# A four-layer message-passing network on one core: table stores on ACT's queue, split stage barriers, layer-norm sums gathered by tile, and staged weights loaded while the edges end

## The chip, the core and the metric

The kernel runs on one core of a Trainium2 chip. A core has five engines, each with its own instruction stream: PE (matrix multiply), DVE (vector), ACT (activation functions), POOL (general purpose; here it also issues all gathers and scatters by index) and SP (it only issues transfers). They meet through semaphores. The metric is the time of one launch in microseconds on the device; lower is better. "Clock" below is the granted clock of PE in the profile's rows, 1.00 for 2.4 GHz and 0.50 for 1.2 GHz.

## What is computed

Four graph layers run one after the other on 6250 nodes of 160 features and 100,000 edges:

```python
def _layernorm(x, axis=-1, eps=1e-05):
    m = jnp.mean(x, axis=axis, keepdims=True)
    v = jnp.var(x, axis=axis, keepdims=True)
    return (x - m) / jnp.sqrt(v + eps)
...
    h = jnp.maximum(_layernorm(x, axis=-1), 0.0)
    x = x + _L0_gnn_ref(h, node_vec1, edge_attr_16, edge_attr_4, src, dst, ...)
    # the same with layers 1, 2 and 3, each with weights and edge features of its own
```

Each layer mixes the normed node features by small matrices (64x64 for the scalars, 32x32 for each of three vector components), gathers the mixed features of one end of every edge, makes edge weights by a small network from the edge's features, multiplies, sums the products by the other end of the edge, mixes the sums again and adds the result to x. Layers 0, 1 and 3 sum by `dst`, layer 2 sums by `src`; so layer 2 needs the edges in another order, `rows_by_src`.

## The kernel before

The nodes are 49 tiles of 128 (NT), and x stays on chip. A layer has five parts, divided by barriers. `stage(e, n)` (L305) lets an engine drain, raise `stage_end` and wait until all five have.

- *Transition.* POOL zeroes the regions of the weights (L724), SP loads them (L546), DVE scales them (L1523 to L1531), PE composes two of L1's (L1100, L1104). The layer norm is made for all tiles together: DVE sums (L1487) and subtracts the mean (L1517), ACT squares (L874), DVE sums the squares (L1581), ACT takes the root (L883). PE then spins (L1083: matmuls of no use, that keep its clock) and all meet at stage 1.
- *Pre.* For each tile ACT norms (L893), PE turns the tile (L1114, L1115), DVE copies it out (L1595, L1596), PE mixes (L1133) and spins, DVE (L1605, L1608, L1610, in L1 with ACT's L899) writes the result into one of two `u` buffers, sets up the sums of the tile (L1613, L1615), and SP stores it to the table in memory (L558; in L2 also the skip part, L560). A `u` buffer is written again once its store has landed. Stage 2.
- *Edges.* 52 iterations of 8 pairs of edge tiles. SP loads rows (L602, L606) into a ring of four slots, POOL gathers table rows (L759, L771), the others compute; PE adds into the sums by L1223. The first three iterations are "mixed" and take tiles one by one. The last loads are a tail after the loop. Stage 3.
- *Post.* For each tile ACT (L1040; POOL's L809 in L2) takes the sums, PE turns and mixes (L1276 to L1297), DVE copies (L1759, L1760), and `result` (L1768 to L1786) adds to x. Stage 4.

Besides, the edges must be brought into `rows_by_src` before L2. That is done in 49 payload rounds: SP loads edge features into a ring of four slots (L527, L529) once the slot is `sent`, and POOL sends each slot with four indirect DMAs (L703), 16 a round. 26 rounds lie in the edges of L0 and L1, 4 and 5 in their post stages, 1 and 1 in the transitions ("gap") to L1 and L2, 8 and 4 in the pre stages of L1 and L2 (the last round has two sends fewer). The order of all this is written out by hand; a queue works in order, so a transfer stands behind whatever its engine waits for.

## Time and profile before

The median of three runs is 7086.35 us (7085.12 to 7111.7). The profiled execution took 7085.37 us, its span is 7082.8 us.

| | busy us | share of the span |
|---|---|---|
| PE matmul | 5460.5 | 77% |
| PE weight load | 3318.4 | 47% |
| DVE | 5731.4 | 81% |
| ACT | 3725.0 | 53% |
| POOL | 4823.1 | 68% |

The stages by the timeline, in us from the span's start:

| layer | transition | pre | edges | post |
|---|---|---|---|---|
| 0 | | 0 to 1067 (with the index work) | to 2401 | to 2487 |
| 1 | 2487 to 2522 | to 2724 | to 4063 | to 4172 |
| 2 | 4172 to 4206 | to 4331 | to 5679 | to 5802 |
| 3 | 5802 to 5837 | to 5912 | to 7001 | to 7083 |

How to read the rows further below: a row of the timeline has the start, the duration, the engine (SPq and the like are an engine's queue of transfers; their duration is that of the issue), the line of the kernel, and the names written and read; in brackets the engine's idle time ahead of it and what ended it. "x4" joins repeated instructions. Everything is from one execution.

### The profile page before, as it was taken

What the parts mean: (1) busy time and instruction counts of PE and PEld (TensorE: products, weight loads), DVE (VectorE), ACT (ScalarE), POOL (GpSimd) and SP (SyncE); (2) the same over time, 40 slices, a digit from 0 to 9 for tenths busy, and PEclk for the clock granted to TensorE, in tenths of its full rate; (3) what the DMA queues carried; (4) which work ended last, traced back from release to release, by engine and by line L of the source; (5) the groups of instructions that cost most, each with busy time, mean ns of one, the idle gap of its engine ahead of it and who ended that gap; (6) DMA issues with size and microseconds to landing.
All of it is one profiled execution on the core that took longest, in us unless ns stands there. A gap on an engine that the chain in (4) does not pass through costs nothing.

```text
span 7082.8 us, 135895 instructions
## 1 busy us (share of the span) xinstructions
PE 5460.5 (77%) x22427; PEld 3318.4 (47%) x22427; DVE 5731.4 (81%) x16680; ACT 3725.0 (53%) x12652; POOL 4823.1 (68%) x4986
## 2 busy tenths in 40 slices
PE   0000236669999977778999977899999977999999
PEld 0000113334555645445777764344444465666667
DVE  9996525559999844557999964899999977999998
ACT  1000112225566522335666633799999924888886
POOL 5777777777777775777777773566666623777774
PEclk9999998889999966779999986999999999999999
DMA  9111113223333322222333322223323212333332
GB/s 339 31 33 34 37 33 68 68 68 79 82 82 82 70 66 62 68 69 73 81 81 81 78 72 68 60 79 79 79 78 79 78 30 54 80 82 82 82 82 66
DMA packets 777677, 529.94 MB, mean 75 GB/s; under 512 B 527980, under 2 KB 705188, under 8 KB 777494
## 3 DMA queue, kind: packets, MB, share of 16 engines
q0 software_dynamic: 210272, 318.16, 17.6%
q1 hardware_dynamic: 552374, 196.04, 11.1%
q10 hardware_dynamic: 14976, 15.18, 0.7%
q14 instruction: 42, 0.34, 0.0%
q8 instruction: 13, 0.21, 0.0%
HBM read 408.67 MB, written 117.02 MB: 74 GB/s over the span
## 4 chain that ended last, share of the span: by engine, by line
PE 34%; POOL 26%; issue 24%; DVE 8%; ACT 3%; DMA 1%; POOLq 1%; DVEq 1%; SPq 1%; PEldq 1%; ACTq 0%; PEld 0%
PE bank L1223 16%; POOL rows_by_dst L678 11%; POOL arena L759 8%; POOL rows_by_src L703 7%; PE bank L1198 3%; PE bank L1133 3%; PE bank L1211 2%; ACT arena L1003 2%; PE bank L1180 2%; PE bank L1176 2%; PE bank L1161 1%; PE bank L1083 1%; DVE arena L1655 1%; DVE arena L1645 1%; DVE arena L1651 1%
## 5 line engine op out<-in xcount | busy, mean ns | idle before, releaser
L759 POOL DMA_INDIRECT arena<-node_table,arena x2502 | 2387.7, 954 | 903.6 <-issue 805.3
L1223 PE MATMUL bank<-arena 128*128 128x384 f32 (+2 forms) x6656 | 2775.5, 541 | 265.8 <-DVE arena L1665 162.4
L1223 PEld LDWEIGHTS bank<-arena 128*128 128x128 f32 x6656 | 1218.6, 197 | 1317.5 <-issue 620.1
L965 ACT ACTIVATE arena<-arena 128x160 f32<-128x160 f32 x2502 | 929.3, 419 | 1103.9 <-DMA arena<-node_table,arena 1100.2
L771 POOL DMA_INDIRECT arena<-node_table,arena x836 | 826.7, 989 | 536.0 <-issue 247.3
L992 ACT ACTIVATE arena<-arena 128x64 f32<-128x64 f32 x3336 | 926.5, 338 | 325.9 <-DVE arena L1649 325.2
L703 POOL DMA_INDIRECT rows_by_src<-arena x782 | 779.6, 997 | 296.3 <-issue 257.3
L678 POOL DMA_INDIRECT rows_by_dst<-arena x780 | 767.7, 984 | 283.7 <-issue 283.7
L1708 DVE TENSOR_TENSOR arena<-arena,bank 128x384 f32 (+2 forms) x1568 | 896.0, 571 | 31.6 <-DVE arena L1708 30.0
L1645 DVE TENSOR_TENSOR arena<-arena 128x192 f32<-128x192 f32 x1251 | 442.5, 354 | 502.3 <-DMA arena<-node_table,arena 494.5
L1201 PE MATMUL bank<-arena 128*128 128x384 f32 x1668 | 703.8, 504 | 0.0
L1003 ACT ACTIVATE arena<-arena 128x64 f32<-128x64 f32 x2508 | 619.5, 336 | 0.9 <-DVE arena L1684 0.2
L1659 DVE TENSOR_TENSOR arena<-arena 128x256 f32<-128x256 f32 x1251 | 516.3, 413 | 0.0
L1114 PE MATMUL bank<-arena 128*96 128x128 f32 x196 | 71.4, 364 | 544.9 <-ACT arena L893 544.9
L938 ACT ACTIVATE arena<-bank 74x256 f32<-74x256 f32 (+1 forms) x840 | 355.4, 423 | 228.0 <-PE bank L1165 112.5
L1665 DVE TENSOR_TENSOR arena<-arena 128x256 f32<-128x256 f32 (+1 forms) x1251 | 469.1, 375 | 0.0
L1651 DVE TENSOR_REDUCE arena<-arena 128x64 f32<-128x192 f32 x1251 | 454.2, 363 | 0.0
L1655 DVE TENSOR_TENSOR arena<-bank,arena 128x192 f32<-128x192 f32 x1251 | 432.8, 346 | 0.0
L838 ACT ACTIVATE arena<-arena 128x30 int32 (+1 forms) x26 | 5.9, 228 | 761.0 <-DMA rows_by_dst<-arena 738.2
L1649 DVE TENSOR_TENSOR arena<-bank,arena 128x128 f32<-128x128 f32 x1251 | 356.8, 285 | 35.7 <-PE bank L1201 19.2
L1183 PE MATMUL bank<-arena 74*128 74x256 f32 x840 | 273.9, 408 | 123.2 <-ACT arena L938 121.3
L1198 PE MATMUL bank<-arena 100*128 100x192 f32 x1668 | 361.1, 341 | 0.0
(214 smaller groups left out, 8974.2 us busy)
## 6 DMA issues: line engine op xcount, KB each, us to landing
arena<-node_table,arena POOLq DMA_INDIRECT x3338
arena<-rows_by_dst SPq DMA_DIRECT2D x1188, 40.0 KB
rows_by_src<-arena SPq DMA_DIRECT2D x30, 994.0 KB, 28.7
arena<-rows_by_src SPq DMA_DIRECT2D x396, 71.0 KB
arena<-in_edge_attr_dram SPq DMA_DIRECT2D x195, 128.0 KB
rows_by_dst<-arena SPq DMA_DIRECT2D x16, 1020.0 KB, 16.5
node_table<-arena SPq DMA_DIRECT2D x196, 80.0 KB
rows_by_dst<-arena POOLq DMA_INDIRECT x782, 2.1
```

The lines of the kernel that those rows point to most:

```text
L678: pool.indirect_dma_start(out=rows_d, out_offset=bass.IndirectOffsetOnAxis(ap=adr[s][:, j:j + 1], axis=0), in_=pay_d[s][:, j, :], in_offse ...
L703: pool.indirect_dma_start(out=rows_s, out_offset=bass.IndirectOffsetOnAxis(ap=pay_s[s].bitcast(I32)[0:n, j, w:w + 1], axis=0), in_=pay_s[s ...
L759: pool.indirect_dma_start(out=b["gath"][s][:, g, :], out_offset=None, in_=table, in_offset=bass.IndirectOffsetOnAxis(ap=b["rows"][q].bitca ...
L771: pool.indirect_dma_start(out=b["gath"][q][:, u, :], out_offset=None, in_=table, in_offset=bass.IndirectOffsetOnAxis(ap=b["rows"][q].bitca ...
L965: ins = act.activation(b["E0"][gs][:, g, :], b["gath"][gs][:, g, :], ACT.Copy, scale=b["rows"][q][:, 2 * (n % 2) + g, sh:sh + 1])
L992: ins = act.activation(b["X"][s][:, g, v:v + 64], b["X"][s][:, g, c["xw"] - 64:c["xw"]], ACT.Copy, scale=b["rows"][q][:, 2 * (n % 2) + g, ...
L1003: ins = act.activation(X[:, u, v:v + 64], X[:, u, c["xw"] - 64:c["xw"]], ACT.Copy, scale=b["rows"][q][:, u, sh:sh + 1])
L1198: ins = pe.matmul(bank[:, 2 + s, wn * g:wn * g + wn], b["hT"][par][0:100, 2 * rp + g, :], b["w2"][0:100, :], start=True, stop=True)
L1201: ins = pe.matmul(bank[:, 2 + s, 0:2 * wn], b["hT"][par][:, rp, :], b["w2"], start=True, stop=True)
L1223: ins = pe.matmul(to, b["S"][s][:, u, :], b["X"][s][:, u, 0:c["aw"]], start=mixed or g == 0, stop=mixed or g == 1)
L1651: dve.tensor_reduce(dot, esh.rearrange("p g m v -> p g v m"), AX_X, ALU.add).then_inc(dot_step, 1)
L1708: dve.tensor_tensor(a, a, sum_bank(L, s), ALU.add).then_inc(summed, 1)
```

## The change

1. The stores of the pre stage in L1 to L3 are issued by ACT, each after the norm of the tile three further on; SP keeps those of L0.
2. `stage` is split into `ended` (drain and signal) and `all_ended` (wait). POOL signals stage 3 before its post sends, and stage 1 before the gap and pre sends, which now form one run of 144 (L1) or 78 (L2). SP does likewise with the payload loads.
3. The whole-array passes of the layer norm in L1 to L3 are gone. DVE's last operation of a tile in the post stage also writes the tile's sum (`accum_out`), ACT's new `squares` the sum of squares.
4. The weights that need scaling are "staged": their region lies at a fixed place, POOL zeroes it early (after stage 2 of the layer before, for L3 after stage 3), and SP loads L1's and L2's at the end of the edges of the layer before, ahead of the tail row loads, L3's between the skip fetches of L2's post stage. The other ("direct") weights keep their place.
5. PE spins with 12 calls instead of 9, at once when the transition begins.

```diff
+        def ended(e):
+            e.drain().then_inc(stage_end, 1)
+        def all_ended(e, n):
+            e.wait_ge(stage_end, ENGINES * n)
         def stage(e, n):
-            e.drain().then_inc(stage_end, 1)
-            e.wait_ge(stage_end, ENGINES * n)
+            ended(e)
+            all_ended(e, n)
...
 # SP, the transition
+                    ended(sp)
+                    if L in (1, 2):
+                        load_rounds(first_round(L - 1, "gap") + 1, IN_GAP[L - 1] + IN_PRE[L - 1] - (0 if L == 1 else 1))
+                    all_ended(sp, stage_of(L, 1))
...
 # SP, the end of the edges
+                if L < 2:
+                    sp.wait_ge(stage_zero, L + 1)
+                    load_staged(L + 1, 0, 99)
                 for s in range(2):
                     rows_free(unit_base(L) + QUADS + s + 5 if L == 2 else unit_base(L) + 2 * (QUADS + s) + 2)
                     for v in range(2):
                         load_pair(s, v, 2 * PAIRS + 4 * s + 2 * v)
                 if L < 2:
                     load_round(first_round(L, "post"))
-                stage(sp, stage_of(L, 3))
+                ended(sp)
                 if L < 2:
                     load_rounds(first_round(L, "post") + 1, IN_POST[L])
+                all_ended(sp, stage_of(L, 3))
...
 # SP, L2's post stage
+                    sp.wait_ge(stage_zero, 3)
+                    for t in range(6):
+                        load_staged(3, 3 * t, 3)
+                        fetch(t + 2, t % 2, t + 1)
...
 # POOL
+                    ended(pool)
                     if L < 3:
                         send_rounds(first_round(L - 1, "gap"), IN_GAP[L - 1])
-                    stage(pool, stage_of(L, 1))
+                        send_rounds(first_round(L, "pre"), IN_PRE[L - 1])
+                    all_ended(pool, stage_of(L, 1))
                     if L == 3:
                         pool.memset(b["agg"], 0.0)
-                    if L < 3:
-                        send_rounds(first_round(L, "pre"), IN_PRE[L - 1])
...
                 stage(pool, stage_of(L, 2))
+                if L < 2:
+                    pool.memset(B[L + 1]["ws"], 0.0).then_inc(stage_zero, 1)
...
-                stage(pool, stage_of(L, 3))
+                ended(pool)
                 if L < 2:
                     send_rounds(first_round(L, "post"), IN_POST[L])
+                all_ended(pool, stage_of(L, 3))
+                if L == 2:
+                    pool.memset(B[3]["ws"], 0.0).then_inc(stage_zero, 1)
...
 # ACT, the transition
-                if L:
-                    act.wait_ge(ln_a, 2 * L - 1)
-                    act.activation(sq, sq, ACT.Square).then_inc(ln_b, 1)
-                    act.wait_ge(ln_a, 2 * L)
...
-                act.activation(ln_rstd, ln_sq, ACT.Sqrt, bias=eps, scale=1.0 / D).then_inc(ln_b, 1)
+                act.activation(ln_rstd, ln_sq, ACT.Sqrt, bias=eps, scale=1.0 / D if L == 0 else 1.0 / D ** 3).then_inc(ln_root, 1)
...
 # ACT, the pre stage of L1 to L3
+                    def store(t, s):
+                        act.wait_ge(u_ready, t + (NB + 3))
+                        act.dma_start(table[bass.ds(t * P, P), :], b["u"][s][:, 0:D]).then_inc(table_out[s], 16)
+                        if L == 2:
+                            act.dma_start(skip_dram[bass.ds(t * P, P), :], b["u"][s][:, 160:352]).then_inc(table_out[s], 16)
...
+                    with act.Fori(1, NT // 2 - 1) as i:
                         for s in range(2):
                             normed(i * 2 + (s + 2), s, i * 2 + (NB + s + 3))
                             if L == 1:
                                 second(i * 2 + s, s, i * 2 + (NB + s + 1))
+                            store(i * 2 + (s - 1), 1 - s)
...
 # ACT, the post stages of L0 to L2
+                def squares(t, s):
+                    act.wait_ge(node_x, t + (NB + 3))
+                    act.wait_ge(squared, t + (NB + 1))
+                    act.activation(b["h"][s], x_tile(t), ACT.Square, bias=arena_col(ln_sum_off, t), scale=-float(D),
+                                   accum_out=arena_col(ln_sq_off, t)).then_inc(squared, 1)
...
 # PE
+                if L:
+                    spin(2, 12)
...
                 if L:
-                    pe.wait_ge(ln_b, 2 * L)
-                    spin(2, 9)
                     stage(pe, stage_of(L, 1))
...
 # DVE, the transition and the last operation of result
-                    means()
-                    dve.tensor_tensor(sq3d, x, mean_of(0, NT), ALU.add).then_inc(ln_a, 1)
+                    dve.tensor_scalar(ln_mean, ln_sum, -1.0 / D, None, ALU.mult)
...
-                if L:
-                    dve.wait_ge(ln_b, 2 * L)
-                    dve.tensor_reduce(ln_sq, sq3d, AX_X, ALU.add).then_inc(ln_a, 1)
...
+                sum_of = lambda t: dict(accum_out=arena_col(ln_sum_off, t)) if L < 3 else {}
...
-                        dve.tensor_tensor(xt, xt, u[:, 192:352], ALU.add).then_inc(node_x, 1)
+                        dve.scalar_tensor_tensor(out=xt, in0=u[:, 192:352], scalar=1.0, in1=xt, op0=ALU.mult, op1=ALU.add, **sum_of(t)).then_inc(node_x, 1)
```

First, SP's queue in the loop of L1's pre stage before: L558 are the table stores, L527 and L529 the two loads of a payload slot, with the semaphore that each waits for.

```order
L558 ISA [waits u_ready]
L558 DMA node_table<-arena 128x160
L520 ISA
L527 ISA [waits sent0]
L527 DMA arena<-in_edge_attr_dram 128x4x64
L529 ISA
L529 DMA arena<-arena 128x4x8
L557 REGISTER_ALU
L558 ISA [waits u_ready]
L558 DMA node_table<-arena 128x160
```

ACT's instructions for one tile of the same loop now: the norm L903, the second half of a mixed tile L909, and the store L934. What moved is the store, from behind a wait for `sent` to behind the waits for `hT_ready` and `f_ready`.

```order
L902 REGISTER_ALU
L903 ISA [waits hT_ready]
L903 ISA
L903 ACTIVATE arena<-arena 128x160
L909 ISA [waits f_ready]
L909 ACTIVATE arena<-bank,arena 128x320
L934 ISA [waits u_ready]
L934 DMA node_table<-arena 128x160
```

Second, POOL from the transition to L1 on, before: memsets, the gap round's loop, and then the wait for the stage.

```order
L724 MEMSET arena 128x960
L710 UNCONDITIONAL_BRANCH
L703 DMA rows_by_src<-arena 107520x71 [waits payload_in0]
L703 DMA rows_by_src<-arena 107520x71 x3
...
L710 REGISTER_ALU
L710 COMPARE_AND_BRANCH
L710 UNCONDITIONAL_BRANCH [waits stage_end]
```

And now, the same place:

```order
L732 MEMSET arena 128x960
L718 UNCONDITIONAL_BRANCH
L711 DMA rows_by_src<-arena 107520x71 [waits payload_in0]
L711 DMA rows_by_src<-arena 107520x71 x3
...
L718 REGISTER_ALU
L718 COMPARE_AND_BRANCH
L718 UNCONDITIONAL_BRANCH
L718 ISA
L711 DMA rows_by_src<-arena 107520x71 [waits payload_in0]
...
L758 MEMSET arena 128x1280 [waits stage_end]
```

The wait for `stage_end` between the two loops of sends has gone behind the second; between them nothing waits but for payload.

Third, SP at the end of L0's edges, where before the tail row loads (L602) came straight after the loop; now (L560 are staged weights, L603 the tail row loads):

```order
L630 COMPARE_AND_BRANCH
L560 DMA arena<-in_L_gnn_Ws_l_a_dram 64x64 [waits stage_zero]
L560 DMA arena<-in_L_gnn_Ws_sc_a_dram 64x64
...
L560 DMA arena<-in_L_gnn_Wv_l_a_dram 32x32 x3
...
L560 DMA arena<-in_L_gnn_Wv_l_dram 96x32
L603 DMA arena<-rows_by_dst 128x80 [waits copies_done,x_ready]
L603 DMA arena<-rows_by_dst 128x80
```

22 weight loads stand ahead of the four row loads there, 13 in L1.

## Rows read from the trace of the kernel before

**Rows 1.** Timeline, POOL and SP's queue (SPq), transition and pre of L1.

```profile
2487.73 3.08 POOL L724 MEMSET arena<- 128x200 f32 x6 [5.40 <-POOLq L307]
...
2497.29 8.15 POOL L703 DMA_INDIRECT rows_by_src<-arena  x1 [0.30 <-issue]
...
2694.14 0.96 POOL L703 DMA_INDIRECT rows_by_src<-arena  x1 [4.32 <-DMA arena<-arena]
...
2724.63 7.44 SPq L606 DMA_DIRECT2D arena<-rows_by_dst  x7
...
2730.79 0.97 POOL L759 DMA_INDIRECT arena<-node_table,arena  x1 [26.80 <-issue]
```

**Rows 2.** Groups of instructions in 2487 to 2522 (busy us, mean ns | idle before).

```profile
L1517 DVE TENSOR_TENSOR arena<-arena 128x7840 f32<-128x7840 f32 x1 | 8.3, 8324 | 0.0
L1487 DVE TENSOR_REDUCE arena<-arena 128x49 f32<-128x7840 f32 x1 | 8.3, 8321 | 12.3 <-POOLq L307 12.3
L874 ACT ACTIVATE arena<-arena 128x7840 f32<-128x7840 f32 x1 | 6.7, 6737 | 34.4 <-DVE arena L1517 34.4
```

**Rows 3.** Windows of the pre stages: PE, PEld, DVE, ACT, POOL, clock, DMA, GB/s.

```profile
2522.00:2566.00 44.00, 41.87 (x197) 27.84 (x196) 23.28 (x74) 17.32 (x35) 32.81 (x34) 1.00 0.30 73
2650.00:2700.00 50.00, 50.00 (x132) 31.75 (x131) 16.79 (x53) 10.96 (x22) 27.24 (x29) 0.50 0.24 58
4206.00:4235.00 29.00, 26.81 (x164) 20.41 (x164) 18.61 (x62) 9.66 (x19) 21.54 (x22) 1.00 0.49 135
4240.00:4331.00 91.00, 88.68 (x308) 68.33 (x307) 41.10 (x124) 14.55 (x28) 35.15 (x36) 0.50 0.31 90
```

**Rows 4.** Timeline, SP's queue and DVE, where the clock falls in L1's pre.

```profile
2566.68 1.03 SPq L558 DMA_DIRECT2D node_table<-arena  x2
...
2568.58 0.55 DVE L1605 SCALAR_TENSOR_TENSOR arena<-bank,arena 128x320 f32<-128x320 f32 x1 [6.47 <-DMA node_table<-arena]
```

**Rows 5.** Timeline, POOL from L1's post stage to L2's first gather.

```profile
4064.57 1.00 POOL L703 DMA_INDIRECT rows_by_src<-arena  x1 [10.20 <-issue]
...
4172.64 2.78 POOL L724 MEMSET arena<- 128x64 f32 x7 [6.70 <-POOLq L307]
...
4338.43 0.99 POOL L771 DMA_INDIRECT arena<-node_table,arena  x1 [39.30 <-issue]
```

**Rows 6.** Groups: L2's post stage with the transition behind it; PE's spin there.

```profile
L1786 DVE TENSOR_TENSOR arena<-arena 128x160 f32 (+1 forms) x49 | 16.2, 330 | 7.4 <-DVE arena L1783 7.4
...
L1083 PE MATMUL bank<-arena 128*128 128x512 f32 x18 | 10.3, 739 | 25.5 <-ACT arena L874 25.5
```

**Rows 7.** Groups of the whole span; last, one line's durations (ns, min/median/max).

```profile
L1411 DVE TENSOR_SCALAR_CACHE_REDUCE arena<-arena 128x784 f32<-128x784 f32 x73 | 69.5, 1027 | 0.3 <-DVE arena L1404 0.3
...
L1411 DVE DVE_READ_ACCUMULATOR arena<-arena (+1 forms) x73 | 6.2, 84 | 0.0
L857 ACT ACTIVATION_READ_ACCUMULATOR arena<-arena 128x1 f32 x26 | 5.0, 194 | 0.0
L1770 DVE SCALAR_TENSOR_TENSOR arena<-bank,arena 128x160 f32 (+1 forms) x98 | 37.6, 384 | 15.3 <-DVE arena L1768 14.8 <-issue 0.5
L893 ACT ACTIVATE arena<-arena 128x160 f32 (+1 forms) x196 | 100.4, 518 | 194.2 <-PE bank L1115 177.5 <-issue 11.2 <-PEq L307 4.8
...
L826 ACTq DMA_DIRECT2D arena<-in_edge_attr_dram x104: 347/353/1233, 3.6 to 910.3; - x104
```

**Rows 8.** Timeline: tail of L0's edges on SP and PE; L1's weight loads.

```profile
2379.74 5.83 SPq L602 DMA_DIRECT2D arena<-rows_by_dst  x4
...
2386.18 0.38 PE L1165 MATMUL bank<-arena 128*74 128x128 f32 x2
...
2490.88 0.55 SPq L546 DMA_DIRECT2D arena<-in_L_gnn_Ws_l_a_dram  x1
...
2503.99 1.11 SPq L546 DMA_DIRECT2D arena<-in_L_gnn_W_fc_dram  x3
```

**Rows 9.** Windows of L2's edges, columns as in rows 3.

```profile
4342.00:4500.00 158.00, 102.67 (x324) 46.55 (x324) 93.94 (x223) 74.48 (x296) 63.62 (x65) 0.77 0.21 48
4500.00:4700.00 200.00, 193.22 (x800) 88.17 (x799) 194.26 (x498) 183.63 (x729) 127.05 (x128) 1.00 0.29 76
```

## What the change does to the time: the prediction

> **What bounds the kernel now.** The page's totals (DVE 81%, PE 77%, POOL 68% busy) name no single engine, so I went by stage. First the timeline of POOL from the end of layer 0's post stage to layer 1's first gather, with SP's row that releases it: the time of a transition plus a pre stage is the distance from the first memset L724 to the first gather, 2487.73 to 2730.79, 243.1 us, and between the last row load SP issues and that gather lie 6.2 us [rows 1]. Second the groups of instructions in the transition: DVE sits idle 12.3 us for POOL's queue to run dry, then makes a whole-array sum of 8.3 us; ACT has waited 34.4 us when its square of 6.7 us begins, and the other two whole-array passes of DVE, L1517 and L1581, stand around it (8.3 us each, the same 128x7840 elements) [rows 2]. Third the windows of the pre stages: PE is the busy engine, at the full clock first and at half of it later, in both L1 and L2 [rows 3]. Fourth what ran ahead of the fall: DVE's L1605 waited 6.47 us for a table store that SP issued only at 2566.68, behind payload loads whose ring slot was not free [rows 4].
>
> A matmul count stands for a tile: 12 of them a tile in L1 (turns 2, mix 8, spin 2), 10 in L2. So L1's pre runs at 44 x 12 / 197 = 2.68 us a tile at the full clock (2.4 GHz) and 50 x 12 / 132 = 4.55 us at the half one (1.2 GHz), L2's at 29 x 10 / 164 = 1.77 and 91 x 10 / 308 = 2.95 us [rows 3]. By the Trainium skill, TensorE: Matmul & The Clock Gate, Part 1, the throttled state is the default and recent activity of the array releases it. Our rows show the half that speaks for this change (the fall after an idle wait) and not the other: in 2650 to 2700 PE is busy 50.00 of 50 us at 0.50, and stays there. By the page a second fall would be given back almost at once; by the row it is kept until the stage ends. The sum below needs neither.
>
> **The change part by part.** *Transition and pre of L1.* POOL no longer waits for everybody between its gap sends and its pre sends, so 16 + 128 = 144 sends follow the memsets. A send is 0.96 us with 0.30 us before it, 1.265 us [rows 1]: 182.2 us. The six memsets of 3.08 us lose the 1280-column one (its share by columns 1.2 us): 1.9. Drain, about 1. From the last send to the end of the stage POOL's queue takes 5.4 us more, the wait that stands before the memsets of before, and then 6.2 to the gather [rows 1]. Together 196.7 against 243.1: **-46 us**. What could be later than POOL: PE now spins 24 matmuls at once (18 take 10.3 us [rows 6], so 13.7), then the offset transposes and DVE's scaling, some 4; 49 tiles at 2.68 are 131; 150 of 190 us, so PE is hidden as long as the clock holds. The payload waits (4.32 us at 2694.14 [rows 1]) go, because SP loads payload with nothing of the stores between. The 8.15 us send stands beside DVE's whole-array add, which goes too.
>
> *Transition and pre of L2.* The same with 78 sends: before, 4172.64 to 4338.43 is 165.8 us [rows 5]. After: memsets 1.7, drain 1, 98.7, 5.4, 6.2: 113. **-53 us.** PE: 13.7 + 1 + 49 x 1.77 = 101.5, then the last stores, against 107 up to the stage's end: hidden, but by 3 us only.
>
> *Stores on ACT.* Two issues a tile in L2. ACT's DMA issues in layer 0 take 0.353 us at the median and 1.233 at most, its norm 0.518 a tile [rows 7]. At the median 1.22 us a tile, under PE's 1.77; at the maximum 2.98. I take the median, since SP's issues of the same store are 1.03 us for two [rows 4]. The buffer of two tiles comes back earlier than on SP, which is what keeps PE from idling.
>
> *The norm's sums in the post stages.* DVE's last operation of a tile gets an accumulator: a read of 0.084 us, plus what the scalar form costs over the plain one, 0.384 against 0.330 [rows 6, 7]: 0.14 us, ends 0 and, from the accumulating 128x784 pass (1.027 us, so 0.21 for 160 columns, all of it taken as extra) 0.29. ACT's squares are 0.518 + 0.194 = 0.71 us a tile [rows 7] on an engine with room; they show only at the end, 0.7. L0's post stage is DVE's: 49 x 0.14 = 6.9 longer, but DVE was done 12.3 us ahead of POOL's queue [rows 2]. L1's post stage is POOL's: 80 sends after a wait of 10.20 us [rows 5], of which the drain takes about 5.4; starting them early gives **-4 us**. L2's has no sends, so 6.9 + 0.7 count in full, and the memset of the weight region adds 1.2 ahead of it: **+9**.
>
> By the Trainium skill, Vector Engine (DVE) Microarchitecture Reference, section 7, a scalar-tensor-tensor with two non-bf16 SBUF sources "halves throughput", and L1's and L2's new form has two such sources. No row here has that form (L1770 reads one from a bank). If it held, the 0.330 us would double and L2's post stage be 16 us longer, the time 6988.
>
> *Weights loaded as the edges end.* SP puts 22 loads, 2490.88 to 2505.10, 14.2 us by the rows less the three direct ones: 13.1 [rows 8], ahead of the tail row loads of L0. Those stood behind 2379.74, and PE wants the first at about 2386.18 [rows 8]; 13.1 later, with landing, they are there at 2391.6: +5.4 on the edges, ends 0 and 13. Together with the post stage's 7.6 that is 13, the same as the 12.3 us of cover (and POOL's sends now start without waiting for the edges to end), so nothing is taken for it; without the cover it is 5. In L1 the 13 loads take 7.5 us and land before they are missed. 0.
>
> *Transition of L2 to L3.* PE waited 25.5 us and spun 10.3 [rows 6]; the spin alone, 13.7, and the stage's end, some 14.5, stay of 35: **-20**, which with the +9 above makes **-11**.
>
> Sum: -46 - 4 - 53 - 11 = -114. The profiled execution took 7085.37 us (span 7082.8 and 2.6 around it), 1 us under the median of the runs, so 6971.4; against the median 6972. **Forecast 6972 us**, own range 6955 to 6992 from the ends of the terms (accumulator -7 to +7, tail load +8, drains 4 each way).
>
> **The rivals.**
> *B, the clock falls again in a pre stage.* PE in L2 has 3 us of slack; a fall after 16 tiles, as before, gives 14.7 + 16 x 1.77 + 33 x 2.95 = 140 against 107: +33, time 7005. In L1 a fall after 17 tiles gives 18 + 17 x 2.68 + 32 x 4.55 = 209 against 190: +19, with both 7024. For: it fell in both before. Against: each fall followed waits for a store behind SP's payload loads [rows 4], and these go. Chance 0.20. (By the page's release rule the fall would cost a few us and B end near 6975.)
> *C, ACT's queue becomes the bound in L2's pre.* At the maximum issue 2.98 us a tile: 14.7 + 146 = 161, +54, 7026; a table store behind ACT's wait for the next norm also delays the two-tile buffer, and then PE idles. Against: only a few of 104 issues are that long. 0.08.
> *D, slower.* Place: the edges of L2. In the mixed iterations PE runs 324 matmuls in 158 us at 0.77, then 800 in 200 at 1.00 [rows 9]; a quad has 24, so 11.7 and 6.0 us a quad. If PE, entering with another phase, is not given its clock back after them (rows 3 show 0.50 kept through a busy stretch), each quad costs 5.7 us more. From 20 quads the gain of 114 is gone, from 26 (149 us) the kernel is over 0.5% slower; at 40 quads 7086 + 114 = 7200, at 26 it is 7121. Against: the granted clock is 1.00 from 4500 on although PE idles a third of the stretch ahead. 0.04.
> *E, the gain is half hidden.* Sends lengthen beside DVE's copies of the pre stage, or the edges stay late where they began late: one of 8.15 us [rows 1] in every 23 of the 222 sends would give back 9.7 x 7.2 = 70, time 7042. 0.06. No change at all (some other engine ends both stages): 0.03.
>
> **How the numbers follow.** Forecast 0.59, B 0.20, C 0.08, E 0.06, no change 0.03, D 0.04. The range 6945 to 7026 holds the forecast's own, B and most of C. What a measurement here can tell from no change is 0.5%, 35 us: faster by more than that is all but the last two, 0.93; within 0.03; slower 0.04.
>
> **What would show it.** In the profile of the changed kernel: 144 sends in one row with 0.30 us between them from about 2491, the first gather of L1 near 2684, of L2 some 100 us earlier than 4338; no whole-array DVE or ACT pass; the granted clock 1.00 to the end of both pre stages; DVE's waits for node_table gone, ACT's store issues near 0.35 us. The forecast is wrong if the clock rows show 0.50 in a pre stage, if the sends are not back to back, if PE's last mix comes after POOL's last send, or if the edges of L2 and L3 (1348 and 1089 us before, by the stage table) change their length.

## The result, and the profile after

The changed kernel takes 7047.05 us (median of 10 runs, 7029.62 to 7060.62) against 7098.48 us for the kernel before in the same series; the ratio is 0.9929, 95% interval 0.9911 to 0.9947. It is faster, by 0.7% and not by the 1.6% forecast, and 7047 lies above the range. (The ten runs of the kernel before lie in two groups, five from 7077 to 7087 us and five at 7110 to 7112, for a reason that no profile shows.) The profiled execution took 7027.07 us, span 7024.9, that is 57.9 us less than the span before.

Where the 57.9 us come from can be read off POOL's timeline alone, since each transition begins with a memset and each pre stage ends with a first gather. After the change (start, duration, engine, line, and in brackets the idle time ahead and its releaser):

```profile
2488.20 2.02 POOL L732 MEMSET arena<- 128x200 f32 x5 [5.40 <-POOLq L310]
...
2672.60 1.05 POOL L711 DMA_INDIRECT rows_by_src<-arena  x1 [0.30 <-issue]
2733.12 1.16 POOL L758 MEMSET arena<- 128x1280 f32 x1 [59.47 <-SPq L310]
2740.34 0.98 POOL L769 DMA_INDIRECT arena<-node_table,arena  x1 [6.05 <-issue]
...
4180.14 1.71 POOL L732 MEMSET arena<- 128x64 f32 x6 [6.70 <-POOLq L310]
...
4297.64 0.99 POOL L781 DMA_INDIRECT arena<-node_table,arena  x1 [14.67 <-issue]
...
5767.48 1.57 POOL L732 MEMSET arena<- 128x128 f32 x6 [10.59 <-ACTq L310]
5779.83 15.78 POOL L752 MEMSET arena<- 128x18816 f32 x1 [10.78 <-PEq L310]
```

These answer to [rows 1] and [rows 5]. Cut into pieces between such rows, in us:

| piece | before | after | moved | predicted |
|---|---|---|---|---|
| start to L1's first memset | 2487.7 | 2488.2 | +0.5 | 0 |
| L1 transition and pre, to the first gather | 243.1 | 252.1 | +9.1 | -46 |
| L1 edges and post | 1441.9 | 1439.8 | -2.1 | -4 |
| L2 transition and pre | 165.8 | 117.5 | -48.3 | -53 |
| L2 edges and post | 1464.1 | 1469.8 | +5.8 | +9 |
| L3 transition, to the memset L752 | 34.3 | 12.4 | -22.0 | -20 |
| the rest | 1246.0 | 1245.1 | -0.9 | 0 |

One piece is off, by 55 us, and it is the whole miss of this execution; the median of the runs is another 20 us higher, which no profile shows. POOL did its part: its last send ends at 2673.65, and then it waits 59.47 us for the others. The windows of L1's pre stage, columns as in [rows 3], say who:

```profile
2488.00:2500.00 12.00, 11.85 (x24) 5.25 (x25) 1.27 (x9) 0.34 (x1) 8.73 (x12) 0.87 0.17 39
2500.00:2506.00 6.00, 2.37 (x17) 1.54 (x15) 2.91 (x15) 1.22 (x3) 4.68 (x5) 0.90 0.24 55
2506.00:2560.00 54.00, 53.78 (x141) 34.20 (x140) 18.11 (x59) 11.64 (x23) 40.89 (x44) 0.50 0.31 72
2560.00:2620.00 60.00, 60.00 (x158) 38.00 (x157) 20.53 (x65) 13.62 (x26) 45.67 (x48) 0.50 0.32 75
2620.00:2680.00 60.00, 60.00 (x158) 38.18 (x158) 20.43 (x65) 13.62 (x26) 40.83 (x43) 0.50 0.31 73
```

The granted clock is 0.50 from the first tile to the last, and PE busy without a break. By the count of matmuls a tile costs 60 x 12 / 158 = 4.56 us, and 49 of them last longer than 144 sends. PE's timeline shows what stands in front of the fall:

```profile
2488.15 12.06 PE L1128 MATMUL bank<-arena 128*128 128x512 f32 x24 [6.91 <-POOLq L310]
2500.05 0.50 PE L1147 MATMUL bank<-arena 96*96 96x96 f32 x4
2501.19 0.86 PE L1151 MATMUL bank<-arena 96*96 96x64 f32 x8 [0.65 <-DVE arena L1602]
2505.04 0.42 PE L1159 MATMUL bank<-arena 128*96 128x128 f32 x1 [2.98 <-ACT arena L903]
```

The change put the spin ahead of the offset transposes; behind it come two short bursts, then 2.98 us of nothing while DVE scales and the stage closes. The first turn, 0.42 us instead of the 0.27 to 0.29 of the full clock, already runs at the half one. In the kernel before, the spin stood behind them and ended 0.72 us ahead of the first turn:

```profile
2511.49 10.60 PE L1083 MATMUL bank<-arena 128*128 128x512 f32 x18 [1.58 <-ACT arena L874]
2522.82 0.29 PE L1114 MATMUL bank<-arena 128*96 128x128 f32 x1 [0.72 <-ACT arena L893]
```

### The profile page after: what moved, and what is told of

Its sections match the earlier page's. It is cut to its first block and busy times, and to the rows that moved or that the text cites. A ratio compares the mean times of both kernels' runs of the same rounds, so it can differ in the third digit from the quotient of the medians.

```text
span 7024.9 us, 136944 instructions
## 1 busy us (share of the span) xinstructions
PE 5448.0 (78%) x22445; PEld 3286.2 (47%) x22445; DVE 5647.5 (80%) x16818; ACT 3776.7 (54%) x12943; POOL 4802.8 (68%) x4986
## 5 line engine op out<-in xcount | busy, mean ns | idle before, releaser
L1268 PE MATMUL bank<-arena 128*128 128x384 f32 (+2 forms) x6656 | 2804.9, 546 | 325.8 <-DVE arena L1706 222.0
L711 POOL DMA_INDIRECT rows_by_src<-arena x782 | 764.6, 978 | 255.7 <-issue 253.5
L1246 PE MATMUL bank<-arena 128*128 128x384 f32 x1668 | 686.3, 493 | 0.0
L1690 DVE TENSOR_TENSOR arena<-bank,arena 128x128 f32<-128x128 f32 x1251 | 356.5, 285 | 46.7 <-PE bank L1246 28.6
L1695 DVE TENSOR_TENSOR arena<-bank,arena 128x128 f32<-128x128 f32 x1251 | 351.0, 281 | 0.0
```

The source lines that it names most:

```text
L711: pool.indirect_dma_start(out=rows_s, out_offset=bass.IndirectOffsetOnAxis(ap=pay_s[s].bitcast(I32)[0:n, j, w:w + 1], axis=0), in_=pay_s[s ...
L1246: ins = pe.matmul(bank[:, 2 + s, 0:2 * wn], b["hT"][par][:, rp, :], b["w2"], start=True, stop=True)
L1268: ins = pe.matmul(to, b["S"][s][:, u, :], b["X"][s][:, u, 0:c["aw"]], start=mixed or g == 0, stop=mixed or g == 1)
```

## The experiments

Two theories. *Gap:* L1's clock was lost in that light stretch, and what brings the rest of the gain is a clock kept through the pre stages. *Stage:* the fall belongs to the pre stage itself (it fell there before as well), wherever the spin stands. Each experiment is told with the distance from first memset to first gather, L1 and L2; for the changed kernel these are 252.1 and 117.5 us. Unless said, ratios are to the kernel before in the same series.

**1. The spin behind the transposes (e1_spin_behind).**

```diff
-                if L:
+                if L > 1:
                     spin(2, 12)
...
                     ins.then_inc(offsets_done, 1)   # behind L1's offset matmuls
+                    spin(2, 12)
```

> The changed kernel with PE's spin of the transition to L1 moved from ahead of the offset transposes and matmuls to behind them, so that it ends where the pre stage begins. Gap theory (between 2500 and 2505 us PE had 2.4 us of work, the granted clock fell at 2506, and it is not given back while the pre stage runs): the clock is 1.00 in L1's pre, a tile takes 2.6 to 2.7 us instead of 4.60, POOL's last send ends the stage, L1's first gather comes near 2685 instead of 2740, and the time falls by 50 to 56 us against the changed kernel. Rival (the fall belongs to the pre stage itself, as it fell there in the kernel before too, at 2566): the first tiles are at 1.00, later ones at 0.50, the first gather comes between 2700 and 2725, and 15 to 40 us are gained. Second rival (the clock is low for a reason that the spin doesn't touch): no change.

6969.25 us, ratio 0.9859 (0.9829 to 0.989); four runs, 6968.18 to 6996.12. L1 195.0, L2 117.7 us. The windows of L1's pre:

```profile
2505.00:2560.00 55.00, 53.98 (x256) 36.47 (x256) 31.99 (x104) 22.66 (x44) 41.87 (x44) 1.00 0.37 87
2560.00:2620.00 60.00, 60.00 (x287) 40.91 (x285) 37.02 (x120) 24.76 (x48) 45.38 (x48) 1.00 0.38 90
```

and POOL is the one that ends the stage:

```profile
2675.78 1.17 POOL L758 MEMSET arena<- 128x1280 f32 x1 [3.44 <-POOLq L310]
2682.80 0.98 POOL L769 DMA_INDIRECT arena<-node_table,arena  x1 [5.86 <-issue]
```

287 matmuls in 60 us against 158. The prediction's sum for this piece was 196.7. Moving one call gives back 57 us: the gap theory holds for L1, and the stage theory falls there, since the clock is 1.00 to PE's last tile. For L2 it does not fall. In this same execution L2's clock went inside the pre stage, at 4206, behind a pause of PE of 0.95 us; a turn then takes 0.42 us instead of 0.27:

```profile
4204.13 1.21 PE L1179 MATMUL bank<-arena 96*128 96x192 f32 x6 [0.95 <-DVE arena L1638]
4207.43 0.42 PE L1160 MATMUL bank<-arena 128*96 128x128 f32 x1
```

So few tiles were left that PE ended near 4230, under the end of POOL's queue, and nothing shows in L2's 117.7.

**2. A spin on both sides (e2_spin_both).** The changed kernel with `spin(2, 6)` added behind the offset matmuls.

> The changed kernel with its spin where it is and a second one, half as long, behind the offset matmuls of L1. Gap theory: the light stretch between the two is 2 us or less and the second spin covers DVE's scaling, so the clock stays or is back at 1.00 when the pre stage begins; PE comes to stage 1 some 6 us later, which POOL's 144 sends hide; time as e1 within 5 us. Rival (falls within the pre stage): as in e1. If e1 gains and e2 does not, it is the light work ahead of the spin that counts, not the one behind it.

6983.22 us, ratio 0.9876 (0.9844 to 0.9908), runs from 6970.57 to 7004.62; L1 194.9, L2 118.6, the clock 1.00 in L1's pre. In the profiled execution (6971.25) the spin ahead of the transposes does no harm and no good once one stands behind them, again 0.72 us ahead of the first turn. The median missed the expectation of 5 us: it is 14 above the first experiment's, from two runs at 6995 and 7005 whose profiles weren't taken; the intervals overlap.

**3. L2's spin cut short (e3_l2_short_spin).** `spin(2, 2 if L == 2 else 12)`.

> The changed kernel with 2 spin calls instead of 12 in the transition to L2, so that PE is idle for some microseconds ahead of L2's pre. Gap theory: the clock is 0.50 in L2's pre from the start, a tile takes 2.9 us, PE ends the stage at 14 + 49 x 2.9 = 150 us behind the transition's start instead of POOL at 107: the first gather of L2 35 to 45 us later, and the time up by as much. Rival (a gap of that size does nothing where the pre stage itself is undisturbed): the clock starts low, rises within some microseconds, and the time is the same within 8 us.

7067.78 us, ratio 0.9984 (0.9974 to 0.9993), L1 252.1 as before it, L2 157.3: 39.8 us more. The ratios say the same (0.9984 against 0.9929 is 39 us of 7085). The plain times don't, since the kernel before took 7082 us in this series and 7098 in that of the changed kernel. The window shows the half clock within the stage, again without a pause of PE (the first turn, at 4186.65, is still at the full one, 2.55 us behind the short spin):

```profile
4200.00:4260.00 60.00, 60.00 (x209) 46.52 (x209) 27.42 (x83) 10.92 (x21) 45.67 (x48) 0.50 0.47 121
```

So it is the same mechanism, switched on in the other layer, at the price that rival B had put on it (+33) within 7 us.

**4. POOL's barriers whole again (e4_pool_unsplit).** `stage(pool, ...)` between the gap and pre sends, and ahead of the post sends.

> The changed kernel with POOL's barriers as before: stage 3 whole ahead of the post sends, stage 1 whole between the gap sends and the pre sends. By my sum the unsplit barrier costs in L2: the gap's 16 sends and the drain of 5.4 us end 28 us behind the transition's start, the pre sends follow, and the drain is paid twice: stage end at 1.7 + 1 + 20 + 5.4 + 62 x 1.265 + 5.4 = 112 against 107, PE 28 + 49 x 1.6 = 107 and the last stores: 6 to 10 us slower in L2. Rival (the split is what brought L2's 48 us): 25 us or more slower. In L1, where PE at half clock ends the stage, PE starts 14 us later and the stage ends 14 later unless the clock comes out otherwise: together 15 to 30 us slower than the changed kernel. If PE is idle for the gap's sends in L2, its clock falls there as well, and another 40 us are added.

7098.08 us, ratio 1.0023 (1.0011 to 1.0035). L1 259.9, L2 175.9: +58 in L2, the case named last in the expectation. PE's spin is over while POOL still sends the gap's round, and the clock is gone:

```profile
4190.00:4220.00 30.00, 14.90 (x30) 6.51 (x30) 4.02 (x20) 2.21 (x5) 18.24 (x24) 0.67 0.21 46
4220.00:4260.00 40.00, 40.00 (x141) 30.91 (x139) 18.28 (x54) 6.76 (x13) 30.55 (x32) 0.50 0.43 114
```

An early spin with whole barriers is slower than the kernel before. How much of L2's gain is the split itself can't be read from this run, since the clock went with it.

**5. The stores back on SP (e5_sp_stores),** from the first experiment's kernel.

```diff
-                        load_rounds(first_round(L - 1, "gap") + 1, IN_GAP[L - 1] + IN_PRE[L - 1] - (0 if L == 1 else 1))
+                        load_rounds(first_round(L - 1, "gap") + 1, IN_GAP[L - 1])
...
+                    with sp.Fori(0, n - 2) as k:
+                        stores_and_round(k, k + r0 + 1)   # SP's queue as in the kernel before
...
```

ACT's own stores are taken out.

> e1_spin_behind with the table and skip stores of L1 to L3 back on SP's queue, interleaved with the payload loads as in the kernel before. Clock theory (a store behind a payload load makes PE idle for about 5 us, the clock falls and stays low till the pre stage ends): L1's clock falls to 0.50 some 40 us into the pre stage and its first gather comes at 2700 to 2720 instead of 2683; in L2 the same, first gather 25 to 35 us later: 6969 + 45 to 65 = 7014 to 7034 us. Rival (the spin's place was all; the stores on SP only cost their waits, which POOL's sends hide): at most 10 us slower than e1.

7063.04 us, ratio 0.997 (0.9952 to 0.9987). L1 238.0 (+43), L2 168.1 (+50), more than the 45 to 65 expected for both. A mean of 0.78 in the first 56 us means that the clock was gone some 30 us into the stage, not 40:

```profile
2504.00:2560.00 56.00, 50.48 (x186) 32.14 (x185) 22.71 (x74) 15.45 (x32) 42.59 (x45) 0.78 0.33 79
2560.00:2580.00 20.00, 20.00 (x54) 12.70 (x53) 7.25 (x23) 4.67 (x10) 15.12 (x17) 0.50 0.28 68
```

The rival (the stores cost only their waits) is out: 93 us hang on whether a store may stand behind a payload load. In L1 the row ahead of the fall is PE's mix at 2537.84, which waited 4.21 us; DVE had waited 5.75 us for a table store.

**6. The whole-array norm passes back (e6_whole_norm),** from the same kernel, spin behind ACT's square.

```diff
-                    dve.tensor_scalar(ln_mean, ln_sum, -1.0 / D, None, ALU.mult)
+                    means()
+                    dve.tensor_tensor(sq3d, x, mean_of(0, NT), ALU.add).then_inc(ln_a, 1)
...
+                    dve.wait_ge(ln_b, L)
+                    dve.tensor_reduce(ln_sq, sq3d, AX_X, ALU.add).then_inc(ln_a, 1)
...
```

ACT squares the whole array again, and `squares` and `sum_of` do nothing.

> e1_spin_behind with the layer norm's sums made by whole-array passes in the transitions again (DVE 8.3 + 8.3 + 8.3 us, ACT 6.7 us), nothing gathered in the post stages, and PE's spin (9 calls) behind ACT's square as before. By my terms: transition of L2 to L3 +20, its post stage -4 to -9, L1 hidden behind POOL's sends unless one of them stands beside a whole-array pass (7 us, seen twice before), L2 35 + 49 x 1.6 + 3 = 116 against 107, +9, or +14 with such a send: together 20 to 40 us slower, 6990 to 7010. Rival (the sums gathered by tile bring nothing, POOL hides the passes in every layer): within 5 us, since the accumulators' cost comes back.

The profiled execution took 7001.86 us (span 6999.6, +33.6): L1 202.7 (+7.7, one send again stands beside a whole-array pass), L2 126.7 (+9.0), L2's post stage 3.8 us shorter, the transition to L3 34.8 against 12.3 (+22.5). In this execution all terms are as expected. The other three runs took 7031 to 7051, so the median, 7035.92 (0.9937, 0.9913 to 0.996), is 34 above the profile and outside the 6990 to 7010 expected; what they lost wasn't seen.

**7. The staged weights loaded at the transition (e7_weights_at_transition),** from the same kernel.

```diff
-                if L == 0:
-                    load_staged(0, 0, 99)
+                if L:
+                    sp.wait_ge(stage_zero, L)
+                load_staged(L, 0, 99)
...
```

The loads at the end of the edges and in L2's post stage are gone.

> e1_spin_behind with the staged weights loaded by SP when the transition begins, as before (their region is still zeroed early). By my sum SP's 13.1 us in L1 and 7.5 in L2 delay DVE's scaling and with it stage 1, but POOL's sends end both stages: 0 there, if PE's clock holds over the gap that comes behind its spin in L2; L0's edges end up to 4 us earlier (a gather waited 3.43 us for the tail rows); L3's 10 us are half hidden by the spin of 12 us: +3. Sum 0 to +5, 6969 to 6975. Rival (clock again): in L2 PE is idle for some 5 us between its spin and the pre stage, the clock falls and the first gather comes 40 us later: 7005 to 7015; the spin in L1 stands behind the transposes, which wait for the weights, so L1 keeps its clock in both.

7014.86 us, ratio 0.9898 (0.9878 to 0.9918), +46. L0's end 3.2 us earlier, L1 195.0 (0), the transition to L3 13.5 (+1.2), and L2 166.0, +48: the rival. The load itself is hidden; the wait it makes between the spin and the pre stage isn't. That wait is only 1.61 us, where the expectation had some 5 and the kernel before has 0.72:

```profile
4134.23 0.29 PE L1153 MATMUL bank<-arena 128*96 128x128 f32 x1 [1.61 <-ACT arena L896]
```

The first turn is still at the full clock; then it falls:

```profile
4119.00:4133.00 14.00, 13.28 (x24) 5.52 (x24) 2.64 (x15) 0.34 (x1) 10.12 (x15) 0.79 0.17 40
4133.00:4140.00 7.00, 5.48 (x20) 3.95 (x20) 2.88 (x10) 2.38 (x5) 5.17 (x7) 0.65 0.39 83
4140.00:4260.00 120.00, 120.00 (x418) 92.79 (x417) 55.26 (x167) 21.32 (x41) 62.14 (x64) 0.50 0.36 98
```

**8. A shorter spin ahead of L3 (e8_l3_spin6).** `spin(2, 12 if L == 2 else 6)`.

> e1_spin_behind with 6 spin calls instead of 12 in the transition to L3, where no sends wait. DVE is done some 5.7 us before PE's spin ends, so stage 1 comes 5 us earlier. If the clock holds over the pre stage: 4 to 6 us faster, 6964. Rival: the shorter spin leaves the clock at 0.50 when the pre stage begins, and 49 tiles at about 2.5 us instead of 1.49 make it 40 to 50 us slower.

Both happened. Six runs: one of 6964.05, four of 7020.98 to 7021.99, one of 7058.16; median 7021.4, ratio 0.9903 (0.9867 to 0.9939). The transition to L3 is 7.2 us instead of 12.3, as expected, and in the profiled execution (7021.32) L3's pre ran at half the clock from its second tile on:

```profile
5708.00:5716.00 8.00, 7.28 (x14) 2.95 (x14) 2.54 (x15) 2.46 (x4) 2.38 (x7) 0.79 0.02 5
5716.00:5850.00 134.00, 131.62 (x390) 91.88 (x388) 66.44 (x196) 24.37 (x48) 14.93 (x1) 0.51 0.10 30
```

The pause ahead of the first turn is the usual 0.72 us here; only the spin ahead of it is shorter:

```profile
5707.95 7.11 PE L1128 MATMUL bank<-arena 128*128 128x512 f32 x12 [2.24 <-ACTq L310]
5715.79 0.29 PE L1160 MATMUL bank<-arena 128*96 128x128 f32 x1 [0.72 <-ACT arena L903]
```

By its time, the run of 6964.05 kept the clock that the profiled one lost, so one program does both (the run itself wasn't profiled). Saving five microseconds left five of six runs 52 us or more above the first experiment.

**9. The stores alone on ACT (e9_stores_alone),** all else as in the kernel before.

```diff
-                    with sp.Fori(0, n - 2) as k:
-                        stores_and_round(k, k + r0 + 1)
+                    with sp.Fori(r0, r0 + whole) as r:
+                        load_round(r)
...
+                            store(i * 2 + (s - 1), 1 - s)   # in ACT's loop, as in the change
```

> The kernel before with one part of the change: the stores of L1 to L3 on ACT's queue, SP left with the payload loads; barriers, norm passes, weights and the spin (9 calls, behind ACT's square and the transposes) as before. Clock theory (what took the clock in both pre stages before was PE idling for a store queued behind a payload load): 1.00 through both pre stages. L1: sends from 2523, 128 x 1.265 + 5.4 + 6.2 put the first gather at 2697 instead of 2731, -34; L2: sends from 4207 less 34, 62 x 1.265 + 11.6, or PE's 49 x 1.57 and the stores: 90 to 95 us behind 4207 against 131.5, -38. Together about -72, 7010 to 7020, that is more than the whole change brought. Rival (the parts need each other; alone the stores bring their waits of 5 to 10 us a stage only): 7060 to 7075.

7046.33 us, ratio 0.992 (0.989 to 0.9951), five runs from 7014.95 to 7062.44. L1 207.8, -35.3 against -34 expected, with the clock at 1.00 through all of it. L2 175.1, +9 against -38: in the profiled execution its clock fell some 20 us into the stage.

```profile
4176.00:4190.00 14.00, 14.00 (x88) 11.01 (x88) 8.77 (x29) 3.35 (x8) 10.65 (x12) 1.00 0.49 134
4190.00:4200.00 10.00, 9.05 (x35) 6.47 (x34) 6.46 (x20) 2.56 (x5) 7.56 (x9) 0.64 0.53 141
4200.00:4300.00 100.00, 100.00 (x348) 77.39 (x348) 45.45 (x138) 17.68 (x34) 41.56 (x43) 0.50 0.31 89
```

The theory behind the expectation, that the clock goes only where a store stands behind a payload load, doesn't cover this fall. What the trace shows ahead of it is one issue of a skip store on ACT's queue of 1.30 us (the median is 0.35), a norm that starts late behind it, and two pauses of PE of half a microsecond:

```profile
4188.08 1.30 ACTq L910 DMA_DIRECT2D node_skip<-arena  x1
4189.96 0.52 ACT L877 ACTIVATE arena<-arena 128x160 f32 x1 [2.03 <-issue]
4190.53 0.31 PE L1113 MATMUL bank<-arena 128*96 128x128 f32 x1 [0.45 <-ACT arena L877]
4191.45 1.20 PE L1132 MATMUL bank<-arena 96*128 96x192 f32 x6 [0.50 <-DVE arena L1595]
4192.95 0.42 PE L1113 MATMUL bank<-arena 128*96 128x128 f32 x1
```

The fastest run, 7014.95, is where the expectation put the kernel with both clocks kept. One part of the change brings in the median what the whole of it does.

**10. A wider spin behind each tile (e10_wide_tile_spin).** The changed kernel, spin of the transition left where it loses the clock, with `SPIN_PRE = {1: 512, ...}` for 256.

> The changed kernel (spin of the transition ahead of the transposes, clock lost at 2506) with the spin call behind each tile of L1's pre twice as wide, 512 columns instead of 256. If longer dense matmuls in the stage give the clock back: a tile costs 2.6 + 0.5 = 3.2 us at 1.00, 49 of them 157, POOL's 195 to the first gather hide it, and L1's first gather comes near 2690 instead of 2740: -45. If the clock stays at 0.50 whatever follows in the stage: a tile costs 4.6 + 1.1 = 5.7 us, the stage gets 52 us longer and the time rises by 50, to about 7095.

6997.62 us, ratio 0.9855 (0.9826 to 0.9884); L1 196.1. More work on PE, 56 us less time in the stage, for the clock came back at the third tile:

```profile
2512.00:2518.00 6.00, 6.00 (x15) 3.25 (x15) 1.63 (x5) 0.93 (x2) 4.78 (x5) 0.50 0.25 56
2518.00:2524.00 6.00, 6.00 (x15) 3.31 (x16) 1.63 (x5) 1.05 (x2) 4.48 (x6) 0.57 0.34 78
2524.00:2540.00 16.00, 16.00 (x65) 9.17 (x66) 7.87 (x26) 5.77 (x11) 12.34 (x13) 1.00 0.36 87
```

In this execution L2, whose tile spin was left at 128 columns, lost its clock within the stage, at 4172, behind a single pause of PE of 0.47 us (144.2 against 117.5 for the distance), which suggested the last two.

**11. Spin behind, and wide in both layers (e11_spin_behind_wide).** `SPIN_PRE = {1: 512, 2: 256, 3: 192}` on the first experiment's kernel.

> e1_spin_behind with wider spin matmuls behind each tile of the pre stages: 512 columns instead of 256 in L1, 256 instead of 128 in L2. At 1.00 a tile of L1 costs 3.1 us (49 are 150, and 15 of transition, against 190), one of L2 1.8 (88 and 14 against 107): both hidden behind POOL's sends. Clock theory with the give-back that e10_wide_tile_spin showed: the time is e1's, 6969, and the runs lie closer together (e1's were 6968 to 6996), because a fall in L2 is given back too. Rival (L2's spin was narrow for a reason: with 1.8 us a tile PE ends L2's stage later than POOL): 3 to 8 us slower than e1, 6972 to 6977. If the clock in L2 falls for other reasons in spite of the wider spin, single runs at 7000 or more remain.

6977.42 us, ratio 0.983 (0.9808 to 0.9851), five runs from 6975.58 to 6979.95. L1 195.5, L2 117.1, so the wider spins are hidden. The profiled span is 11.8 us above the first experiment's, and 7.8 of that lie ahead of L1's first memset, reached at 2495.6 instead of 2487.8, where the two programs are the same; the kernel of the twelfth experiment, in the same series, reached it at 2490.3 where the profile of before has 2487.7, so a part belongs to the series. (POOL's last wait there is 8.13 us for ACT, where all other kernels have 5.40 us for POOL's own queue; why is open.) L2's clock is 1.00 to PE's last tile, and PE has no pause above 0.3 us in the stage (4150 to 4232): the wider spin covers the waits, so that here the clock need not come back. The ratio is the lowest of all kernels here, though its interval overlaps the first experiment's, and the runs lie within 4.4 us of each other.

**12. The kernel before with the wider spins alone (e12_before_wide),** two numbers changed.

> The kernel before, all of it, with only the wider spin matmuls in the pre stages (512 columns in L1, 256 in L2). If what the change and the experiments moved is mostly the clock: the fall in L1 at 2566 is given back soon after it, L1's first gather comes near 2731 - 50 x (1 - 2.9/4.6) and so some 15 to 25 us earlier, bounded by the stores' waits and the payload behind them (128 sends from 2523 end at 2685 at best); L2's fall at 4235 likewise, 10 to 30 us: 7085 - 25 to 55 = 7030 to 7060. Rival (the waits for stores take the clock again each time it is given back): 7070 to 7100.

7023.6 us, ratio 0.9894 (0.9869 to 0.9919), four runs from 7021.65 to 7024.06. L1 209.1 against 243.1, L2 134.0 against 165.8. After a store's wait the clock dips and comes back where it had stayed away in [rows 3]:

```profile
2575.00:2600.00 25.00, 23.42 (x84) 13.36 (x84) 10.95 (x35) 6.88 (x14) 19.20 (x20) 0.88 0.34 82
2600.00:2680.00 80.00, 76.72 (x294) 43.64 (x293) 37.97 (x121) 23.80 (x48) 60.82 (x64) 0.95 0.34 81
```

With the norm passes, the barriers, the loads and the stores all as they were, that is 66 us, more than the 25 to 55 expected; the whole change brought 51 (0.9894 against 0.9929, the intervals just overlap). It was not tried whether one of the two widths brings most of it.

## Why the prediction was wrong

*The step that failed* is the sentence on what could be later than POOL in L1: PE "then the offset transposes and DVE's scaling, some 4; 49 tiles at 2.68 are 131; 150 of 190 us, so PE is hidden as long as the clock holds". The 4 us were in the sum as time and were not looked at as what they are, a stretch of light work behind a spin that exists to keep the clock. It was in view: the order of the change shows the spin go from behind the transposes to ahead of them, and the prediction itself wrote both numbers down. 49 tiles at 4.6 us instead of 2.68 are 94 us more, of which POOL's slack of 40 took its share and the first gather came 55 us later than forecast. With that one call moved back the kernel takes 6969 us; the forecast was 6972 (as ratios, 0.9859 with 0.9829 to 0.989, and 0.984). Each of its pieces then lies within some 5 us of its term, and the small errors cancel.

*Rival B* had the mechanism and the consequence and, for the profiled execution, the wrong place. It put the fall 17 tiles into L1's stage, behind a wait for a store, at +19, and argued against itself that those waits go. Only the waits for table stores went (none after, 11.2 us in four before). DVE's waits for skip stores in L2 became more: 20.4 us in 29 after, 7.4 in seven before. In L2 the clock held in the profiled execution all the same; in the first, ninth and tenth experiment it fell there inside the stage, as the rival said, and the copy of DVE ahead of each fall had waited for a skip store (1.82, 2.23 and 1.33 us). In L1 another gap took the place of the waits. Its L2 figure, +33, was measured as +40 and +48 with the clock low from the first tiles on.

*The rule on release* that the prediction set against the row of 0.50 through a busy stretch (the Trainium skill, TensorE: Matmul & The Clock Gate, Part 1: recent activity releases the throttle) holds in these traces only in part. With wider spin matmuls in the loop the clock came back, at the third tile. But windows in which PE was busy in every microsecond stayed at 0.50 in five more places (L1 after, L2 with the short spin, with the whole barriers, with the late weights, with the stores alone). The prediction's reckoning by the rule, a few us for a fall, was wrong for each of these.

*Terms that held.* L2's transition and pre -48.3 for -53; in the first experiment's kernel L1's 195.0 for 196.7. A send stayed at 0.96 + 0.30 us over all 144. ACT's store issues took 0.352 us at the median and 0.416 at most for the table (147 of them), 0.347 and 0.460 for the skip part (49), so rival C did not come about here; the one issue of 1.30 us in the ninth experiment shows that the long ones it feared exist, and that one stood ahead of a fall of the clock. The transition to L3 came to 12.4 us for 14.5. L2's post stage grew by 3.8 us, and by 4.9 with the memset ahead of it, for 9: the accumulator's read is 0.083 us, but the scalar form costs nothing over the plain one:

```profile
L1079 ACT ACTIVATE arena<-arena 128x160 f32 (+1 forms) x147 | 63.0, 429 | 12.1 <-issue 3.8 <-DVE arena L1814 3.3
...
L1830 DVE SCALAR_TENSOR_TENSOR arena<-arena 128x160 f32 (+1 forms) x49 | 16.1, 328 | 12.4 <-DVE arena L1827 12.3
...
L1830 DVE DVE_READ_ACCUMULATOR arena<-arena (+1 forms) x49 | 4.1, 83 | 0.0
```

L1830 has two fp32 sources on chip and takes 0.328 us where L1786 took 0.330 [rows 6]. The halved throughput that the Trainium skill (Vector Engine (DVE) Microarchitecture Reference, section 7) gives for this form doesn't show; the measurement decides, and the 16 us it would have cost are not there.

*The tail of L0's edges* came as worked out (PE has its rows at 2391.05 for 2391.6; it waits 6.44 us, POOL 3.43), but it is not free, as the prediction had it. POOL's queue ends L0's post stage, and it starts later by what POOL waited: the first post send is at 2402.26, without the weight loads there (seventh experiment) at 2398.58, and L1's first memset comes 3.2 us earlier. Against the kernel before, where that send is at 2401.68, the loss is hidden by the sends no longer waiting for the barrier.

*What stays open.* The ten runs of the changed kernel spread from 7029.62 to 7060.62, and its one profile is of an execution at the lower end (7027.07, with L2's clock kept to PE's last tile). That the slower ones lost part of L2's clock fits the profiles of the first, ninth and tenth experiment, where it fell after different numbers of tiles, and the narrow spread once the tile spins are wide, but no profile of such a run was seen. Nor is it shown what decides a fall in L2: a pause of 0.47 us stood ahead of one in the tenth experiment, and a pause of 0.43 us in the profile of the changed kernel took nothing. Nor was it tried how much narrower than 512 columns L1's spin could be.

## What to carry to other kernels

When an edit moves matmuls that only keep the clock, or anything that stands between them and the work they protect, write out what PE does in each microsecond from the last dense matmul to the first one that matters, and price the stage at both clock levels. A gain that rests on an engine being hidden holds only at the clock at which it was hidden: here 40 us of slack at one level was a deficit of some 55 at the other. And before taking waits away one by one, try the cheap edit that makes the clock come back by itself: two numbers in the kernel before brought 66 us where the whole change brought 51, with intervals that just overlap.

## What was not expected of the hardware

- PE can be busy for 120 us without a break (418 matmuls, 4140 to 4260 in the seventh experiment) and keep a granted clock of 0.50; with spin matmuls of 512 instead of 256 columns in the same loop of L1's stage it went from 0.50 to 1.00 within 12 us of the first of them (2514.11, tenth experiment).
- Ahead of the fall in L1 PE had 1.4 us of matmuls between 2500.05 and 2505.04; in the kernel before, with 0.72 us of idling at that place, it didn't fall there. With 1.61 us of idling ahead of L2 it did (seventh experiment), and with 0.72 us behind a spin of 7.11 us instead of some 12 it did too (eighth).
- Inside L2's pre stage it fell behind pauses of PE of 0.95 us, of 0.45 and 0.50, and of 0.47 us (first, ninth and tenth experiment).
- The outcome differs from run to run of one program: 6964 and 7021 us in the eighth experiment.
